# Two score tiles of the next maxima ahead of the first block of probability products, and the maxima turned behind the first pair

**Profile.** One profiled execution on the slowest core, in us unless ns is written; L12 is line 12 of the kernel. 1 busy time (PEld: TensorE's weight loads), 2 busy tenths in 40 slices (PEclk: granted clock), 3 DMA queues, 4 the chain that ended last, 5 costly groups with the idle time before them and its releaser, 6 DMA issues.

```text
span 1563.3 us, 26790 instructions
## 1 busy us (share of the span) xinstructions
PE 1447.5 (93%) x8965; PEld 988.7 (63%) x8965; DVE 1210.1 (77%) x2448; ACT 931.2 (60%) x1684; POOL 746.5 (48%) x1651
## 2 busy tenths in 40 slices
PE   6899999798999999896999998988999999989998
PEld 5653334677899988784643344887875333478885
DVE  7779996766798677657899997577877999766643
ACT  4448887344566654575478887433744888754432
POOL 0565640354474543125656666767665666660000
PEclk9999999988999999997999999999998999999999
DMA  8765530035845554427645523111165453100001
GB/s 212 208 181 123 136 95 3 16 50 136 242 136 152 157 140 119 135 80 209 201 124 141 134 51 38 15 6 19 6 202 173 118 142 95 6 2 1 1 1 61
DMA packets 105061, 158.91 MB, mean 102 GB/s; under 512 B 35028, under 2 KB 71878, under 8 KB 104792
## 3 DMA queue, kind: packets, MB, share of 16 engines
q1 hardware_dynamic: 98396, 142.36, 30.4%
q0 software_dynamic: 6528, 14.85, 8.7%
HBM read 113.45 MB, written 39.10 MB: 98 GB/s over the span
## 4 chain that ended last, share of the span: by engine, by line
PE 69%; DVE 17%; DMA 3%; issue 3%; ACT 3%; SPq 3%; POOL 2%; another core or an unknown queue 0%; DVEq 0%; ACTq 0%; POOLq 0%
PE psum L1600 21%; PE psum L1786 11%; PE psum L1775 9%; PE psum L1749 9%; PE psum L2043 7%; PE psum L2180 5%; DVE bn L2390 1%; PE psum L1659 1%; PE psum L1925 1%; DMA raw_a<-in_L_cond_b 1%; DVE x_norm L2418 1%; DVE hid_lo L3025 1%; POOL moe_y_end L1158 1%; PE psum L2320 1%; DMA slot_tokens_d<-token_numbers,row_slots 1%
## 5 line engine op out<-in xcount | busy, mean ns | idle before, releaser
L1519 ACT ACTIVATE probs<-psum 128x512 f32<-128x512 f32 x768 | 401.9, 601 | 85.8 <-PE psum L1775 85.3
L2578 DVE TENSOR_REDUCE minus_max<-psum 128x1 fp32r<-128x512 f32 x450 | 288.7, 683 | 37.4 <-PE psum L1749 35.9
L1749 PE MATMUL psum<-k_stack,q_stack 54*128 54x512 f32 x768 | 246.2, 455 | 9.9 <-DVE minus_max L2578 2.7
L1600 PE MATMUL psum<-x_split,w_hi 128*128 128x512 f32 (+1 forms) x684 | 244.5, 401 | 11.2 <-DVE x_tail L2436 4.7
L1775 PE MATMUL psum<-q_stack,k_stack 55*128 55x512 f32 x768 | 243.0, 449 | 1.6 <-DMA q_stack<-minus_max_t 1.1
L1059 POOL TENSOR_TENSOR qr_m<-qr_m 64x8 f32<-64x8 f32 (+35 forms) x544 | 196.6, 361 | 42.6
L1786 PE MATMUL psum<-probs,o_t 128*19 128x512 f32 x1536 | 206.7, 611 | 6.1 <-ACT o_t L1498 3.2
L2573 DVE TENSOR_REDUCE minus_max<-psum 128x2 fp32r<-128x1024 f32 x159 | 193.9, 1220 | 18.5 <-PE psum L1749 18.4
L1775 PEld LDWEIGHTS psum<-q_stack,k_stack 55*128 55x128 f32 x768 | 118.5, 187 | 128.2 <-ACT probs L1519 114.5
L1749 PEld LDWEIGHTS psum<-k_stack,q_stack 54*128 54x128 f32 x768 | 116.2, 188 | 130.6 <-DVE minus_max L2578 62.4
L1054 POOL TENSOR_TENSOR qr_m<-qr_rows 64x288 f32<-64x288 f32 (+31 forms) x64 | 47.3, 739 | 243.6 <-DMA qr_rows<-qr_rows 243.6
(11 more groups left out here) (409 smaller groups left out, 3270.2 us busy)
## 6 DMA issues: line engine op xcount, KB each, us to landing
qk_parts_d<-qk_parts SPq DMA_DIRECT2D x48, 512.0 KB, 4.7
raw_b<-in_L_cond_w SPq DMA_DIRECT2D x36, 432.0 KB, 4.7
q_stack<-qk_parts_d SPq DMA_DIRECT2D x96, 144.0 KB
k_stack<-qk_parts_d SPq DMA_DIRECT2D x96, 144.0 KB
raw_a<-in_L_cond_w SPq DMA_DIRECT2D x36, 384.0 KB
q_stack<-qk_parts_d SPq DMA_DIRECT2D x96, 72.0 KB
k_stack<-qk_parts_d SPq DMA_DIRECT2D x96, 72.0 KB
moe_out_d<-branch SPq DMA_DIRECT2D x9, 576.0 KB, 3.0
```

Of the source, the lines that this page charges most:

```text
L1519: act.activation(PE_[:, v // 4, 2 * hf + pr, :], psum[:, score_bank(16 * i + v), :], ACT.Exp, scale=SCALE).then_inc(s_e, 1)
L1600: i = pe.matmul(dst, a, r, start=(n == 0), stop=(n == len(terms) - 1))
L1749: return pe.matmul(psum[:, bank, :], Q6[half(hf, STK), g, pr, P * qt:P * qt + P], K6[half(hf, STK), g, pr, :], start=True, stop=True)
L2578: dve.tensor_reduce(MX[:, i % 2, col:col + 1], psum[:, bank, :], AX.X, ALU.max, negate=True).then_inc(s_mx, 1)
```

**Timings so far.**

- time, median of 3 runs: 1561.16 us (1556.47 to 1564.34)
- the profiled execution: 1565.02 us, span 1563.3 us
- TensorE (PE) busy: 1447.5 us, 93%
- VectorE (DVE) busy: 1210.1 us, 77%
- ScalarE (ACT) busy: 931.2 us, 60%
- exponentials, L1519: x768, mean 601 ns
- row maxima of one tile, L2578: x450, mean 683 ns
- row maxima of a pair of tiles, L2573: x159, mean 1220 ns
- score tiles, L1749: x768, mean 455 ns
- transposed tiles, L1775: x768, mean 449 ns
- products with probabilities, L1786: x1536, mean 611 ns

**Reference program.**

```python
h = _modulate(_layernorm(x), shift_msa, scale_msa)
qkv = (h @ W_qkv + b_qkv).reshape(b, l, 3, H, D)
q, k, v = (qkv[:, :, 0], qkv[:, :, 1], qkv[:, :, 2])
scores = jnp.einsum('blhd,bmhd->bhlm', q * scale, k)     # scale = 18 ** -0.5
attn = jax.nn.softmax(scores, axis=-1)
o = jnp.einsum('bhlm,bmhd->blhd', attn, v).reshape(b, l, c)
x = x + gate_msa * (o @ W_proj + b_proj)
```

**Change tried.** The first block of products of group i goes from the end of the group's turn on TensorE to the next turn, behind that turn's first two score tiles. On VectorE the maxima of group i + 1 are turned behind the first pair maximum of group i + 2, no longer ahead of it.

```diff
--- before.py
+++ after.py
@@ -1806,6 +1806,7 @@
                         mod_rows(l + 1, k)
 
                 maxima(0, 2)
+                previous(0)
                 turned(0, 3)
                 maxima(2, 4)
                 rows_of_next(0)
@@ -1832,7 +1833,6 @@
                 turned(12, 13)
                 maxima(14, 16)
                 turned(13, 16)
-                use_probs(l, i, 0)
 
             def last_groups(l):
 
@@ -1852,7 +1852,9 @@
                     proj(l, 0, t)
                     proj(l, 0, t + 1)
 
-                last_scores(l, 0, 4)
+                last_scores(l, 0, 2)
+                use_probs(l, c - 1, 0)
+                last_scores(l, 2, 4)
                 turned(c, 0, 2)
                 use_probs(l, c - 1, 1)
                 turned(c, 2, 4)
@@ -2580,6 +2582,8 @@
             def row_maxima(l, i):
                 for u in range(0, 8, 2):
                     pair_max(l, i, u, 0)
+                    if u == 0:
+                        turn_max(l, i - 1)
                     one_max(l, i, u + 1, 0, 2)
                     one_max(l, i, u + 1, 1, 3)
 
@@ -2590,10 +2594,10 @@
 
             def attention(l, i):
 
-                if i + 1 < B * HG:
-                    turn_max(l, i + 1)
                 if i + 2 < B * HG - 1:
                     row_maxima(l, i + 2)
+                elif i + 1 < B * HG:
+                    turn_max(l, i + 1)
                 if i + 2 == B * HG - 1:
                     last_maxima(l)
                 if i + 2 == B * HG:
```

**Outcome.** About level: a run takes 0.41% more time than it did.

The changed kernel took 1566.7 us (median of 42 runs, 1555.73 to 1576.69) against 1559.64 us of the kernel before (42 runs, 1552.23 to 1565.17). The ratio is 1.0041, 95% interval 1.0027 to 1.0055: slower by 6.4 us, where I had forecast a gain of 2 us. The two profiled spans are 1567.1 and 1563.3 us.

A forecast was written before the change was run, and what follows sets the result against it. It took a loop of TensorE and ScalarE, not VectorE's wait, to set the 10.06 us group. Of 14 us read by VectorE alone it booked 10 to 20%, about 2 us, giving 1559 us, range 1547 to 1566.

The forecast's parts named there:

- VectorE's wait is slack: Before each group's first pair maximum: VectorE's 0.33 us wait is mostly slack and will move to a later pair.
- the 14 us: Gain read by VectorE alone: 42 first pairs (three layers, 14 groups) x 0.33 us; 1547 us if VectorE set the pace.
- The same tiles and the same block lie between: TensorE, last transposed tile to the next group's first: the change only swaps order inside this dense part, its work unchanged.
- The 2 us given back: Whole kernel: 10 to 20% of VectorE's 14 us counted as gain, about 2 us.
- The way to the other side: Two score tiles hold up the block when their banks come free late: 0.25 us per group, 1571 us; slower 0.10.
- The later turning is harmless: VectorE's turning of the maxima, one reduction later: costs about 1.2 us of a distance of nearly a group to its use.
- a loop of TensorE and ScalarE: Within a group: exponentials, last transposed tile and block of products close a loop that sets the pace, rather than VectorE's wait.

**Why the prediction was wrong in its sign and right about the slack.**

**The main cause.** TensorE takes its work in program order, and the change put two score tiles, which must wait until VectorE has reduced banks 0 and 1, ahead of a block of products that waits for nothing of VectorE. In the changed kernel the last transposed tile loads its weights at 850.20 us. VectorE's last pair maximum ends at 850.42 (849.20 + 1.22), and the score tiles load at 850.53. Only then comes the block, at 850.99: 0.79 us behind the transposed tile, in place of 0.43. Behind the block TensorE has two tiles fewer to do and gets 0.25 us back. What is left is 0.11 us here, and 0.10 us on average: a group took 10.15 us in place of 10.05. With that reduction reading half of its keys, 0.54 us shorter, the two tiles loaded 0.07 us behind the transposed tile, in place of 0.33, the group took 10.05 us again, and the time agreed with that of the kernel before (ratio 1.0001, 0.9972 to 1.0031). With as much taken from the first pair maximum, another reduction of the same engine, the loss stayed (10.13 to 10.20 us per group, ratio 1.0050, 1.0024 to 1.0075).

The Trainium skill, in "TensorE: Matmul & The Clock Gate", "The mechanism", calls matmuls "strict FIFO, no reordering". The trace agrees: the block's weights loaded 0.46 us after those of the score tiles and not ahead of them, though its own operands were ready (it needs the first four exponentials of its group, and the transposed tile ahead had waited for the thirteenth; its bank was copied out by 848.19 us, 847.59 + 0.60).

**VectorE's wait is slack: right.** The prediction refused to book the 14 us that 42 waits of 0.33 us promise; the trace has 12 such waits per layer, 36 in all, which would be 12 us. It called VectorE the fullest engine. VectorE was busy for 9.70 of 10.06 us, but TensorE for all 10.06. VectorE's only wait was the one attacked. With 0.54 us of its work per group removed from the old order nothing got faster (10.04 to 10.07 us per group, ratio 1.0010, 0.9979 to 1.0041), and its wait grew from 0.33 to 0.86 us. The prediction also said that VectorE would wait for a later pair instead; it did, for 0.36 us.

The Trainium skill, in "Perfetto Trace Analysis", "Identifying Performance Opportunities", advises to find the most-contended engine and to look at what blocks it in its gaps. Here VectorE's gap was real and repeated, and making its first pair start without a wait only moved the gap to the next pair and cost time: the measurement decides.

**"The same tiles and the same block lie between": the step that failed.** The prediction counted TensorE's work in the stretch between the last transposed tile and the next group's first, found it unchanged, and called the swap neutral. The work is unchanged: from the last transposed tile to the second block the old order takes 2.55 us, and so does the new one where the reduction ends early enough. But a reordered queue also reorders its waits, and these two tiles carry one. Before, they came behind the block, at 851.48 us, more than a microsecond after the banks were free; ahead of it TensorE reaches them 0.26 us before they can load. The trace of before told this: the last pair maximum starts at 849.06 and takes 1.22 us, so the banks come free at about 850.28, while the last transposed tile loads at 850.07 and nothing else would stand ahead of the two tiles. The step put this hold-up at nothing; it cost 0.10 us per group, about 4 us in all.

**The 2 us given back: zero.** The forecast booked 10 to 20% of the 14 us as a gain. That share had no row behind it. Freed of its wait, the new order ran at the old pace and no faster.

**The way to the other side: right in kind, too large, too unlikely.** The prediction named this hold-up as its strongest rival, at 0.25 us per group and 1571 us. The groups grew by 0.10 us on average. The two tiles did load 0.26 us late, but the block only 0.13: it came 0.79 us behind the transposed tile, and TensorE takes 0.66 us anyway with two score tiles between. The whole kernel lost 6.4 us and not the 10 that this rival forecast. Slower by over 0.5% got a chance of 0.10; the measured 0.41% lies just inside the middle band. The hold-up deserved to be the likeliest case, at some 4 us of loss.

**The later turning is harmless: right.** Alone it measured 0.9987 (0.9970 to 1.0004); TensorE's new order alone gave the whole loss (1.0045, 1.0017 to 1.0072).

**What stays open.** The longer groups explain about 4 us; the interval of the measured ratio is 4.2 to 8.6 us. In the two profiles the last groups of layers 1 and 2 took 1.0 and 1.6 us longer as well (15.38 against 14.36 us, 15.42 against 13.82), the second at a mean granted clock of 0.80 against 0.90. With the old order such a group took 13.8 to 14.6 us in three kernels, with the new one 14.3 to 16.2 in four, one profile each. Whether the order of work makes the clock fall sooner there was not tried. The first of the two had nearly equal clocks (0.89 against 0.90); there TensorE waited 0.43 us for VectorE's normalised rows, which it hadn't before.

A second wait rides on the same two tiles. As the first of their group they also need its queries and keys, which DMAs bring. In each of the four profiles with the new order TensorE stood idle for the keys once or twice in the regular groups, with the block behind them (0.19 us in the changed kernel, 0.21, 0.24, 1.20 and 1.63 in the others); in the three profiles with the old order it never did, though once it waited 1.05 us for another DMA. This may be part of the rest, and was not tested.

```profile
143.41 0.50 PE L1749 MATMUL psum<-k_stack,q_stack 54*128 54x512 f32 x2 [0.19 <-DMA k_stack<-qk_parts_d]
```

What sets the 10.05 us of a group isn't shown either. The prediction named a loop of TensorE and ScalarE. The runs show only that VectorE's work doesn't set it; no run changed ScalarE's work, and TensorE alone, busy throughout, is a rival.

**What to carry to other kernels.**

When work moves in an in-order queue, list for every moved instruction what it waits for and when that comes, and compare it with the moment at which it would now be reached; equal work is no proof of equal time. A short, regular wait on a nearly full engine is worth something only if the group's length goes by it. To tell load from timing on an engine, take the same work away at two places.

**What the runs showed of the hardware.**

- A reduction's end and the next one's start overlap in the profile: in the changed kernel the last pair maximum ends at 850.42 us and the next reduction starts at 850.33. The weights of the score tile that waited for it load at 850.53, 0.11 us after its end.
- With two score tiles loading 0.33 us behind a transposed tile in place of 0.07, the block behind them came 0.79 us behind it in place of 0.66: half of the tiles' delay reached the block.
- A disturbance shows as one long group in an otherwise even row: in the kernel before one group of layer 0 took 12.89 us at a mean granted clock of 0.87, its neighbours 10.07 and 10.06 us at 1.00 (full, 2.4 GHz). TensorE had been busy all the time in the group ahead, but in the long one it stood idle for 1.05 us, waiting for the turned maxima from a DMA, and from 154.0 to 157.0 us the granted clock was 0.50 (1.2 GHz). A line of the timeline, and three stretches:

```profile
153.74 1.04 PE L1775 MATMUL psum<-q_stack,k_stack 55*128 55x512 f32 x3 [1.05 <-DMA q_stack<-minus_max_t]
```

```profile
138.10:148.20 10.10, 10.10 (x66) 3.84 (x68) 9.74 (x14) 8.79 (x19) 7.14 (x22) 1.00 0.55 162
148.20:161.10 12.90, 11.85 (x66) 4.17 (x68) 9.88 (x14) 8.73 (x19) 7.59 (x22) 0.87 0.63 147
161.10:171.10 10.00, 10.00 (x66) 3.74 (x66) 9.64 (x14) 8.66 (x18) 5.46 (x10) 1.00 0.47 102
```

A stretch has its length, then busy us and instructions of TensorE, its weight loads, VectorE, ScalarE and GpSimd, the granted clock, DMA share and GB/s. That one group is 2.84 us longer than the others, as much as the change costs in two layers, so the distance between groups shows the change, and a single whole time does not.
